# Row loads ahead of adapter gathers, an early DRAM copy of the adapters, and Toeplitz rows ahead of the codes

## What was changed

Three things. (1) Layer 0's loop on SyncE becomes a function with its first turn peeled; in all other turns the four transfers of the upper Toeplitz half stand between the two halves of the codes instead of behind both and the table parts. (2) The adapters A, which SyncE gathered from the weights into `zw` by four transfers of 64 KB for each pair of tiles, are gathered during layer 0's FFN, two samples a block, into a DRAM array `la_store` laid out as `zw` is; `zw` is then filled by one transfer for each pair. (3) In layer 1 the second row tile of each pair is issued ahead of the adapters, not behind them.

```diff
-            with sp.Fori(0, NQ) as q:
+            def quad_in(q, first):
+
                 sp.wait_ge(xm_done, q + 1)
...
-                for half in range(2):
+                def codes_in(half):
                     sp.wait_ge(oh_done, q * 4 + 2 * half + 2)
...
+                def toeplitz_in(part, sem_in, used):
+                    sp.wait_ge(used, q + 1)
+                    for hh in range(4):
+                        sp.dma_start(toe[:, hh, 512 * part:512 * part + 512],
+                                     toe_src[bass.ds(q, 1), :, hh, 512 * part:512 * part + 512]).then_inc(sem_in, 16)
+
+                codes_in(0)
+                if not first:
+                    toeplitz_in(1, toe_hi_in, conv_hi)
+                codes_in(1)
                 sp.wait_ge(parts_stored, 16)
                 sp.wait_ge(lb_done, q * 4 + 4)
                 sp.sem_inc(held, 1)
                 sp.dma_start(lp, lp_src[bass.ds(q, 1)]).then_inc(lp_in, 16)
-                sp.wait_ge(k_stored, 80)
-                for part, sem_in, used in ((1, toe_hi_in, conv_hi), (0, toe_lo_in, conv_done)):
...
+                if first:
+                    sp.wait_ge(k_stored, 80)
+                    toeplitz_in(1, toe_hi_in, conv_hi)
+                toeplitz_in(0, toe_lo_in, conv_done)
+
+            quad_in(0, True)
+            with sp.Fori(1, NQ) as q:
+                quad_in(q, False)
...
             for j in range(NB):
...
+                for n in range(max(0, 2 * j - 2), 2 * j):
+                    who = one_id(n)
+                    sp.dma_start(la_store[n // 4, :, :, R0 * (n % 4):R0 * (n % 4) + R0],
+                                 lora_a[bass.ds(who, 1)].rearrange("n p k r -> (n p) k r")).then_inc(la_put, 16)
...
             def lora_in(v):
                 if v >= 2:
                     sp.wait_ge(z_full, v - 1)
-                for n in range(4):
-                    who = one_id(4 * v + n)
-                    sp.dma_start(zw[v % 2][:, :, 4 * R0 + R0 * n:5 * R0 + R0 * n],
-                                 lora_a[bass.ds(who, 1)].rearrange("n p k r -> (n p) k r")).then_inc(la_in[v % 2], 16)
+                sp.dma_start(zw[v % 2][:, :, 4 * R0:8 * R0], la_store[v]).then_inc(la_in[v % 2], 16)
...
-            x1_row_tile(3)
-            for v in range(2, 8):
-                x1_row_tile(2 * v)
-                lora_in(v)
-                x1_row_tile(2 * v + 1)
+            for t in range(3, NT):
+                x1_row_tile(t)
+                if t % 2 and t >= 5:
+                    lora_in(t // 2)
```

More of the change, by code:

```diff
@@ L99, in build_kernel @@
     wb_store = nc.dram_tensor("wb_store", (B * R0, L), F32).ap()
+    la_store = nc.dram_tensor("la_store", (8, P, KC, 4 * R0), F32).ap()
     gb_store = nc.dram_tensor("gb_store", (B * R0, GC), F32).ap()
@@ L280, in build_kernel @@
         wb_out = sem("wb_out"); gb_out = sem("gb_out"); gb_in = sem("gb_in"); zf_full = sem("zf_full"); zw_made = sem("zw_made"); stat_made = sem("stat_made")
-        la_in = [sem("la_in0"), sem("la_in1")]; z_full = sem("z_full"); zh_done = sem("zh_done")
+        la_put = sem("la_put"); la_in = [sem("la_in0"), sem("la_in1")]; z_full = sem("z_full"); zh_done = sem("zh_done")
         inter_done = sem("inter_done"); x_used = sem("x_used")
@@ L361, in _, with one_id @@
             slots = sorted_rows.rearrange("(j p) r -> j p r", p=P)
+            lora_a = a["L1_cond_lora_A"].rearrange("n (k p) r -> n p k r", p=P)
+            def one_id(n):
+                return sp.value_load(ids[0:1, n:n + 1], min_val=0, max_val=63)
+            sp.wait_ge(ids_in, 16)
             for j in range(NB):
@@ L372, in _ @@
                     sp.dma_start(w2_raw[j - 1], a["L1_ffn_W"][P * (j - 1):P * j, :]).then_inc(w2_in, 16)
-            sp.wait_ge(ids_in, 16)
-            lora_a = a["L1_cond_lora_A"].rearrange("n (k p) r -> n p k r", p=P)
+                for n in range(max(0, 2 * j - 2), 2 * j):
+                    who = one_id(n)
+                    sp.dma_start(la_store[n // 4, :, :, R0 * (n % 4):R0 * (n % 4) + R0],
+                                 lora_a[bass.ds(who, 1)].rearrange("n p k r -> (n p) k r")).then_inc(la_put, 16)
             lora_b = a["L1_cond_lora_B"].rearrange("n (k p) r -> n p k r", p=P)
@@ L379, in _ @@
             x1_tiles = x1_rows.rearrange("(t p) l -> t p l", p=P)
-            def one_id(n):
-                return sp.value_load(ids[0:1, n:n + 1], min_val=0, max_val=63)
             def weight_tile(i):
@@ L431, in _ @@
             sp.wait_ge(zw_made, 2)
+            sp.wait_ge(la_put, 16 * B)
             for v in range(2):
@@ L1014, in z_unit @@
                 pe.wait_ge(xt_done, 4 * v + 4)
-                pe.wait_ge(la_in[v % 2], 64 * (v // 2) + 64)
+                pe.wait_ge(la_in[v % 2], 16 * (v // 2) + 16)
                 if v >= 2:
```

## The program it belongs to

```python
def layer0(x):
    # causal long convolution, one kernel per channel h of 64, by FFT
    y = irfft(rfft(x * mask, n=2 * L) * rfft(kernel, n=2 * L))[..., :L] + x * mask * D[:, None]
    u = y * mask
    # FFN: 4-bit or 8-bit table weights, chosen per token by its norm
    y = where(norm(u) > 64, u @ dequant(qweight, lut8, 8).T, u @ dequant(qweight, lut4, 4).T) + bias
    return x + y

def layer1(x):
    A, Bm = lora_A[ids], lora_B[ids]          # 32 samples, each [1024, 16], chosen from 64
    c = x @ W1 + b1 + 2.0 * (x @ A) @ Bm.T
    H = c @ W2.T + b2                         # then a small low-rank expert mix, added to H
    return x + H + ((c @ A2) * p_mix(H, c)) @ Bmat * 0.5
```

## Baseline

| what | us |
|---|---|
| time, median of 3 | 1308.97 (1302.68 to 1309.72) |
| the profiled execution: its own time | 1312.11 |
| its span | 1310.2 |
| TensorE matmul busy | 1073.7 (82%) |
| VectorE busy | 564.9 (43%) |
| ScalarE busy | 253.6 (19%) |
| GpSimd busy | 306.7 (23%) |
| layer 0's loop of 16 turns, first to last convolution product | 118.8 to 553.9 |

### Profiler output for the unedited kernel

One profiled execution on the slowest core, in us unless ns is written; L12 is line 12 of the kernel. 1 busy time (PEld: TensorE's weight loads), 2 busy tenths in 40 slices (PEclk: granted clock), 3 DMA queues, 4 the chain that ended last, 5 costly groups with the idle time before them and its releaser, 6 DMA issues.

```text
span 1310.2 us, 22551 instructions
## 1 busy us (share of the span) xinstructions
PE 1073.7 (82%) x7798; PEld 745.7 (57%) x7798; DVE 564.9 (43%) x1259; ACT 253.6 (19%) x684; POOL 306.7 (23%) x261
## 2 busy tenths in 40 slices
PE   0006888989878888869999999899995558999998
PEld 0004555655555555534444444699994447777776
DVE  5984778777787777811010222522100102212211
ACT  3292111212212112210000000322213211100000
POOL 6641343333333333323322343100000000000000
PEclk9997999999999899979999999899997778999999
DMA  5123456654555544354433331464113331142231
GB/s 114 52 84 107 117 149 175 186 150 132 144 170 179 155 141 132 117 198 150 140 127 101 109 113 65 97 116 46 17 63 95 85 96 60 42 139 96 85 109 49
DMA packets 172726, 147.43 MB, mean 113 GB/s; under 512 B 108701, under 2 KB 136861, under 8 KB 172552
## 3 DMA queue, kind: packets, MB, share of 16 engines
q1 hardware_dynamic: 159352, 119.47, 32.8%
q0 software_dynamic: 7472, 26.88, 6.0%
q10 hardware_dynamic: 5856, 0.44, 0.3%
HBM read 115.17 MB, written 31.58 MB: 112 GB/s over the span
## 4 chain that ended last, share of the span: by engine, by line
PE 64%; DMA 11%; SPq 8%; DVE 7%; issue 4%; ACT 3%; ACTq 1%; DVEq 0%; POOL 0%; POOLq 0%
PE ps L983 24%; PE ps L953 18%; DMA ruv<-k_pad 7%; PE ps L859 7%; PE ps L875 6%; SPq L352 3%; PE ps L1020 3%; SPq L341 3%; PE ps L1076 2%; DMA act<-x_rows 2%; DVE act L1289 2%; DMA sorted_rows<-act,slot 1%; PE ps L939 1%; ACT w L643 1%; ACT w L650 1%
## 5 line engine op out<-in xcount | busy, mean ns | idle before, releaser
L859 PEld LDWEIGHTS ps<-ruv,act 128*128 128x128 bf16 x3072 | 190.1, 100 | 141.4 <-issue 70.5
L859 PE MATMUL ps<-ruv,act 128*128 128x136 bf16 x3072 | 220.7, 228 | 38.4 <-ACT w L666 38.2
L1255 DVE COPY_PREDICATED ps<-w,ps 128x384 f32<-128x384 uint8 (+7 forms) x768 | 211.9, 325 | 85.5 <-PE ps L859 76.6
L953 PE MATMUL ps<-w,act 128*128 x544 | 238.1, 595 | 0.9 <-ACT act L708 0.8
L983 PE MATMUL ps<-mt,xs 128*128 128x512 f32 x768 | 184.3, 399 | 0.0
L875 PE MATMUL ps<-ruv,w 128*32 128x512 f32 (+3 forms) x1536 | 156.3, 502 | 30.1 <-DMA ruv<-k_pad 27.4
L540 POOL TENSOR_TENSOR ruv<-w,cst 128x408 bf16<-128x408 bf16 x128 | 118.4, 948 | 261.7 <-PE ps L859 197.1
L953 PEld LDWEIGHTS ps<-w,act 128*128 128x128 f32 x544 | 102.5, 191 | 123.7 <-issue 123.7
L983 PEld LDWEIGHTS ps<-mt,xs 128*128 128x128 f32 x768 | 144.7, 189 | 36.5 <-issue 7.4
L983 PE MATMUL ps<-w2t,xs 128*128 128x356 f32 (+1 forms) x864 | 143.0, 328 | 3.3 <-DVE w2t L1352 3.3
L983 PEld LDWEIGHTS ps<-w2t,xs 128*128 128x128 f32 x864 | 142.7, 191 | 3.6 <-issue 3.6
(11 more groups left out here) (200 smaller groups left out, 844.0 us busy)
## 6 DMA issues: line engine op xcount, KB each, us to landing
ruv<-k_pad SPq DMA_DIRECT2D x128, 256.0 KB, 5.3
act<-code_lo SPq DMA_DIRECT2D x128, 128.0 KB
act<-x_rows SPq DMA_DIRECT2D x32, 512.0 KB, 3.9
ruv<-sorted_rows SPq DMA_DIRECT2D x17, 520.0 KB, 3.5
w<-in_x SPq DMA_DIRECT2D x64, 128.0 KB, 5.3
out_rows<-act SPq DMA_DIRECT2D x16, 512.0 KB, 2.9
w<-in_L_ffn_W SPq DMA_DIRECT2D x8, 512.0 KB, 4.6
w<-in_L_cond_W SPq DMA_DIRECT2D x8, 512.0 KB, 4.7
```

The lines of the kernel that those rows point to most:

```text
L859: mm = pe.matmul(ps[:, 2 + 2 * j + g, at:at + A17 * 8], oh[pr % 2][:, g, k * P:k * P + P], lb[pr % 2][:, g, part].rearrange("p o a -> p (o ...
L953: mm = pe.matmul(ps[:, bank, :], y_t[j % 2][:, k], w01[:, bass.ds(kind * (KC * L) + (L * k + TC * half), TC)], start=(k == 0), stop=(k == ...
L1255: ve.copy_predicated(rows[:, :, :, 0:w], m.unsqueeze(3).broadcast_to([P, 2, 8 * (end - first), w]), rows[:, :, :, w:2 * w]).then_inc(mux[s ...
```

## On the chip

Faster: a run takes 4.7% less time than it did.

The changed kernel took 1246.72 us (median of 4, 1245.31 to 1247.83) against 1309.35 us before: a ratio of 0.9531, 95% interval 0.9497 to 0.9565, or 62.6 us less. The profiled execution has a span of 1244.0 us against 1310.2 us.

The account below looks back on a forecast made before the run. TensorE was taken to starve for x1 rows in layer 1's row stage and wait for Toeplitz rows in layer 0's loop: 1309 - 40 - 20 = 1249 us, between 1231 and 1268 us 8 times in 10.

Parts of the forecast that it names:

- the sum of 60 us: Whole kernel: 40 us from layer 1's row stage and 20 us from layer 0's loop, taken off 1309 us.
- the row stage: Layer 1: row tiles issued before the z unit land in time, removing 40 of TensorE's 45.1 us of row waits.
- layer 0's loop: TensorE's Toeplitz-row waits, 27.4 us in 15, should go; 20 us counted, as part returns as waits for ScalarE.
- two costs: Row stage: SyncE spends 1073.30 to 1077.80 us on four gathers, then issues the row tile, landing 4.03 us later.
- an earlier issue of the lower half: Layer 0's loop: upper Toeplitz half goes a few us earlier, so the lower is issued earlier; part of the 20 us.
- a shorter queue: Layer 0's loop: the lower Toeplitz half finds fewer transfers ahead than in the old burst; part of the 20 us.
- The early gathers: FFN stage: 32 added transfers of 64 KB, expected hidden because TensorE is busy and row blocks load well ahead.
- The way to a slower kernel: DRAM-to-DRAM copies delay sorted rows in SyncE's queue: 100 us back, about 1349 us; slower by over 0.5% given 0.03.

## Afterwards

### Why the prediction was right

The forecast was 1249 us and the time is 1246.72. The main cause of the gain is the order in which SyncE issues the row tiles in layer 1: with only that order changed, and all adapter gathers left as they were, the kernel took 1268.25 us against 1309.65, which is 41.4 of the 62.6 us. That the sum of 60 us came so near is partly luck: the row stage gave 9.4 us more than was counted, and layer 0's loop 3 to 6 us less.

The row stage was to give 40 us, by the claim that a row tile issued as soon as its buffer is free has some 6 us until it is needed and lands in 4. The mechanism held: TensorE's wait for rows fell from 45.1 to 2.0 us, with a median landing of 4.5 us. The size was off: the stage lost 49.4 us (116.3 to 66.9). The term that was missing is TensorE's clock. While TensorE waited 45.1 of 116.3 us, the granted clock of the stage was 0.76, so that part of the stage ran at the lower level of 1.2 GHz; with the waits gone it is 0.97, and TensorE's busy time for the same products fell from 67.4 to 54.4 us. Against that, 6.7 us came back as a new wait, of the transposes for ScalarE's evictions (0.8 to 7.5 us), mostly in the three pairs in which ScalarE converts a tile for the main products first. Waits 43.1, plus 13.0 of clock, less 6.7, is 49.4 us. The Trainium skill's page "TensorE: Matmul & The Clock Gate" (section "HAM oscillation — how this bites in real kernels") tells of a kernel in which waits for DMA let the clock fall again and again; the traces here agree (0.76 with 45.1 us of row waits, 0.82 with 21.9, 0.92 with 6.1, 0.97 with 2.0).

Behind the wait were two costs that the prediction took together: the row tile stood behind the adapters, and the adapters took 4.5 us to issue as four gathers. They don't add. With one transfer in place of four gathers and the old order, the stage was 92.2 us, since TensorE still waited 21.9 us for rows that were issued late; with the new order and the old gathers it was 72.0 us; with both, 66.9 us. A wait in SyncE's program for the low-rank products (57.5 us in 6 waits before the change) held back the row tile, which needed no such wait. The Trainium skill's page "DMA: Bandwidth & Descriptors" (section "Anatomy of one DMA — SWDGE (gpsimd) path") notes of transfers that a semaphore is waited for by the issuing sequencer, before dispatch, and not by the DMA engines; the trace agrees, as the row tile was issued only after the gathers behind that wait.

Layer 0's loop was to give 20 of 27.4 us of waits for Toeplitz rows, with 7.4 us lost to waits for ScalarE. It gave 16.9 us between the two profiled executions, and 13.9 us by the medians with the loop's change alone. The split was not the one expected: one wait of 8.3 us belongs to the first turn, where the change keeps the old order, and it stayed (8.6 us after). The rest went, 18.8 us in all, and the waits for ScalarE rose by only 2.6 us (38.2 to 40.8). The prediction divided a total over 15 waits where one wait was 8.3 us long, and the row showed it. Of the two reasons that it gave, an earlier issue of the lower half and a shorter queue, the first isn't needed: with the lower half held back by 2.8 us the kernel took 1247.88 us, and TensorE's waits for these rows from the second turn on were 0.2 us, against 18.3 before. The delay put its issue back to where it stood before the change (2.9 against 2.8 us after the last convolution product of the turn before). What differed was the queue: from its first issue to the landing of its last transfer the lower half took 9.0 us right behind the upper half and 6.3 us on its own.

The early gathers were to be hidden in the FFN stage, and were: it took 286.2 us before and 286.4 after. The way to a slower kernel, copies that hold up the sorted rows, didn't come about: TensorE's wait for sorted rows is 8.2 us in one wait, 8.4 before.

### What to carry to other kernels

In a queue that issues in program order, look for what stands in front of the transfer that an engine waits for: a load that needs only a free buffer should not follow one that waits for a later result. Price such a wait by its own length and also by the clock of the products around it, when the stage's granted clock is low. Before dividing a total of waits by the number of turns, look at its longest one: a first turn can hold a third of it and be out of the change's reach.

### What was not expected

Taking away 43.1 us of waits shortened the products themselves: the low-rank products of `z_unit` fell from 461 to 380 ns and the transposes from 343 to 277 ns each, with the same operands; with half of the waits left (21.9 us) they took 448 and 325 ns. The four gathers a pair were worth little once they stood behind the row tiles: with their 4 us or so of issue for each pair they cost 5.1 us over the whole stage (72.0 against 66.9 us). And 32 gathers between two DRAM arrays, with a median landing of 3.7 us each, ran beside the FFN at no measurable cost (286.4 against 286.2 us).
